# A graph transformer's dense part: projection by blocks, summed onto the turned base rows, with its weight on a semaphore of its own

## The chip, the cores and the metric

One Trainium2 chip, one of its cores. The metric is the device time of one execution in microseconds (us), as the median over several executions. The core's engines run side by side and meet only through semaphores: TensorE (matmuls and turns of 128x128 tiles, PE in the profile, its weight loads PEld), VectorE (DVE), ScalarE (ACT), GpSimd (POOL) and SyncE (SP), which here issues DMAs.

## The reference, cut to what matters

2500 nodes with 256 features go through a graph attention layer, a layer of eight experts, a graph transformer layer and a last expert layer. What is changed lies in the transformer layer, in float32:

```
attn = segment_sum(Vh[src] * a, dst)        # edges and one loop per node
h = attn @ Wo + bo
h = x + h                                   # x: the normalized rows
h = batch_norm(h, bn1_g, bn1_b)             # mean and variance over all nodes
h2 = relu(h @ W1 + b1) @ W2 + b2
h = batch_norm(h + h2, bn2_g, bn2_b)
```

## The kernel before

A program of nine phases, written by hand for each engine: every engine has one list of instructions in a fixed order, with waits on semaphores between them, and nothing reorders them but TensorE's own weight loads. The phase that matters here is `transformer_dense` (line 2205). Ahead of it the edges' messages have been summed into `acc`; after it comes `last_layer`.

The 2500 nodes are padded to 2560, twenty tiles of 128 (NT), and go in five blocks of four tiles (NB = 5, SUB = 4, TB = 512 nodes). 256 features are two slices of 128 (KB = 2). So "a bank" is 128 features by 512 nodes, one of ten (block, slice) pairs, `i = b * KB + kb`. Rows lie with nodes on the partitions, and have to be turned, by transposes of TensorE, into columns with features on the partitions before a product can use them. Products are made in three terms (high·high, high·low, low·high, line 168): ScalarE makes the high part (line 160), VectorE the low part (line 165).

Before, the phase goes step by step over all five blocks:

1. VectorE finishes the attention: some small operations up to line 2276, then for each block three large ones, lines 2286 to 2289, the second of which needs the block's rows of `v`, loaded by SyncE (line 2246). `attn_ready` counts blocks.
2. TensorE turns the ten banks of `attn` into `ps[0..3]` (line 2424), ScalarE makes the high part of each bank (line 160, `copied`), VectorE the low part (line 165, `lows_ready`), which frees the bank.
3. ScalarE has made the high parts of Wo, W1 and W2 ahead of that, once all ten small and large loads have landed (one semaphore, `loaded`). VectorE makes Wo's low part behind the fourth bank, those of W1 and W2 behind the tenth.
4. TensorE turns the base rows `s.xn` into `ps[4..7]` (line 2433), and ScalarE copies each bank to `mid` (line 2394).
5. TensorE makes the ten banks of the projection, six products each; VectorE adds bias and base to each (line 2353) and takes its statistics (line 2303).
6. VectorE aggregates the statistics (line 2310), ScalarE takes the root (line 2396, with a table load), VectorE normalizes bank by bank, ScalarE and VectorE split it, and TensorE starts the two feed-forward products. A second batch norm ends the phase.

Step 4's copies wait for all of `attn`, `mid` being laid over `acc`:

```
act.wait_ge(base_turned, i + 1)
if i == 0:
    act.wait_ge(attn_ready, NB)
act.activation(mid[:, i % KB, block_cols(i // KB)], ps[4 + i % 4][:, :], ACT.Copy).then_inc(base_copied, 1)
```

and the products for all copies (`pe.wait_ge(base_copied, NB * KB)`). SyncE's queue at the start of the phase is: five loads of `v`, the base rows' tiles 10 to 19, Wo, W1, W2, and seven vectors. GpSimd only clears old semaphores in this phase.

## Time and profile before

| | us |
|---|---|
| median of 3 runs | 2303.47 |
| lowest, highest | 2297.96, 2310.57 |
| profiled execution, its own time | 2296.5 |
| its span | 2294.8 |

Over the span VectorE is busy for 1644.1 us (72%), TensorE for 1597.4 (70%), GpSimd for 1451.8 (63%) and ScalarE for 834.9 (36%). `transformer_dense` runs from about 2010 to 2140 us of the span; the part up to its first batch norm ends near 2061. Times of rows are microseconds from the span's start. A row of a timeline has the start, the duration, the engine, the line, the operation and its operands, how many instructions of the kind it merges, and in brackets how long the engine had been idle and what ended that. The granted clock of TensorE (PEclk) is a share of 2.4 GHz: 1.00 is 2.4 GHz, 0.50 is 1.2 GHz.

### The profile page before, as it was taken

Reading aid. Unit: us, or ns where it says so; the run is one execution under the profiler, and the core shown is the slowest. Engines: PE = TensorE matmul, PEld = TensorE weight load, DVE = VectorE, ACT = ScalarE, POOL = GpSimd, SP = SyncE. Lnnn points to the kernel's source line nnn. Section 1 sums busy time; section 2 is a strip of 40 time slices with the busy share of each in tenths; the row PEclk is TensorE's granted clock in tenths of the full one; section 3 lists DMA queues with packets and bytes.
Section 4 is the critical chain, followed back from the end, with each engine's and each line's share of the span. In section 5 each row is a group of like instructions: output and inputs, shape, how many; then the busy total and the mean of one; then the engine's idle time right before and its main releaser. Section 6 shows DMA issues by size and latency. Waiting matters only on the chain. (4 is left out here: it accounts for less than half of the span.)

```text
span 2294.8 us, 38473 instructions
## 1 busy us (share of the span) xinstructions
PE 1597.4 (70%) x9905; PEld 1294.3 (56%) x9983; DVE 1644.1 (72%) x2687; ACT 834.9 (36%) x2138; POOL 1451.8 (63%) x1557
## 2 busy tenths in 40 slices
PE   5598136888756665397779995026788989749498
PEld 4477025566544444397667774024566666548387
DVE  6688834999754556777448889963688888586766
ACT  4365100000000002476223332043566777425554
POOL 4777777777777774628067777787777777600050
PEclk9699557999887777598879998567899999879799
DMA  5646644666433335245163667653666666330101
GB/s 163 219 131 219 210 142 144 217 205 207 125 106 106 106 107 157 102 159 157 57 193 108 201 215 255 208 182 108 199 208 214 215 208 198 102 93 1 47 10 36
DMA packets 132988, 346.47 MB, mean 151 GB/s; under 512 B 39881, under 2 KB 66521, under 8 KB 119347
## 3 DMA queue, kind: packets, MB, share of 16 engines
q0 software_dynamic: 66144, 180.94, 27.3%
q1 hardware_dynamic: 63407, 158.51, 19.6%
q10 hardware_dynamic: 3364, 6.16, 0.8%
q8 instruction: 31, 0.51, 0.1%
q14 instruction: 42, 0.34, 0.0%
HBM read 262.24 MB, written 83.28 MB: 151 GB/s over the span
## 5 line engine op out<-in xcount | busy, mean ns | idle before, releaser
L1355 DVE TENSOR_TENSOR ms_msg<-e_ring,ms_ps_w 128x1040 f32<-128x1040 f32 (+1 forms) x352 | 436.1, 1239 | 341.6 <-SPq L1280 338.1
L1374 PE MATMUL ms_ps_m<-ms_msg,ms_pick 128*128 128x260 f32 x1408 | 408.5, 448 | 196.5 <-DVE ms_msg L1355 113.1
L893 POOL DMA_INDIRECT e_ring<-table,e_index x465 | 440.2, 947 | 141.5 <-issue 137.2
L1374 PEld LDWEIGHTS ms_ps_m<-ms_msg,ms_pick 128*128 128x128 f32 x1408 | 303.9, 224 | 301.1 <-issue 247.2
L1374 PE MATMUL ms_ps_m<-ms_msg,all_xn 128*128 128x272 f32 x1408 | 378.9, 432 | 106.1 <-issue 80.8
L893 POOL DMA_INDIRECT e_ring<-table,l_index x369 | 350.4, 950 | 114.3 <-issue 109.9
L1374 PEld LDWEIGHTS ms_ps_m<-ms_msg,all_xn 128*128 128x128 f32 x1408 | 283.1, 208 | 201.7 <-issue 142.8
L935 POOL DMA_INDIRECT w_staged<-table,l_stage_index x256 | 266.3, 1040 | 86.6 <-issue 65.3
L768 PE MATMUL sc_ps_e<-sc_keys,sc_hot 125*128 125x100 bf16 (+1 forms) x3840 | 291.9, 230 | 21.3 <-DVE all_xn L713 18.4
L768 PEld LDWEIGHTS sc_ps_e<-sc_keys,sc_hot 125*128 125x128 bf16 x3840 | 256.2, 98 | 68.9 <-DVE all_xn L713 24.6
L670 ACT ACTIVATE sc_rows<-sc_ps_b 125x512 bf16<-125x512 f32 x320 | 173.1, 596 | 225.0 <-remote 99.8
L713 DVE TENSOR_REDUCE all_xn<-sc_ps_e 128x800 f32 (+1 forms) x240 | 235.8, 984 | 18.2 <-PE sc_ps_e L768 12.9
L1300 ACT ACTIVATE ms_ps_w<-all_xn 128x16 f32 x176 | 33.0, 187 | 562.8 <-DVE ms_msg L1355 562.2
L935 POOL DMA_INDIRECT e_ring<-table,e_stage_index x160 | 160.9, 1006 | 48.6 <-issue 44.2
L1350 DVE TENSOR_TENSOR all_acc<-all_acc,ms_ps_m 128x260 f32 (+1 forms) x352 | 148.4, 422 | 2.2 <-DVE all_acc L1350 1.3
L1341 DVE SCALAR_TENSOR_TENSOR ms_pick<-graph_dst_col,graph_tile_base,ms_ps_lane 128x512 f32<-128x512 f32 x176 | 130.2, 740 | 2.0 <-issue 1.5
L2696 POOL TENSOR_TENSOR all_xn<-all_xn,last_b 128x256 f32<-128x256 f32 x20 | 19.4, 1006 | 175.1 <-DVEq L2638 175.1
L1305 ACT ACTIVATE ms_gap<-graph_lane_row,ms_offset 128x128 f32<-128x128 f32 x352 | 119.8, 387 | 0.0
L756 PE MATMUL sc_ps_b<-sc_pair,sc_which 128*128 (+1 forms) x242 | 82.5, 401 | 46.0 <-DMA sc_pair<-src_pair 29.5
L708 DVE TENSOR_SCALAR sc_hot<-sc_rows,all_node_of 125x1024 bf16<-125x1024 bf16 x160 | 81.3, 509 | 35.6 <-PE sc_ps_e L768 30.9
L1313 ACT ACTIVATE all_xn<-ms_gap,ms_one 128x256 f32<-128x256 f32 x176 | 89.5, 508 | 0.0
L1341 DVE SCALAR_TENSOR_TENSOR all_xn<-graph_dst_col,graph_tile_base,ms_ps_lane 128x256 f32<-128x256 f32 x176 | 83.2, 473 | 0.3
(515 smaller groups left out, 2722.0 us busy)
## 6 DMA issues: line engine op xcount, KB each, us to landing
ahead<-w_staged SPq DMA_DIRECT2D x32, 1056.0 KB
e_ring<-ahead SPq DMA_DIRECT2D x32, 1056.0 KB
ahead<-e_ring SPq DMA_DIRECT2D x20, 1040.0 KB, 4.4
e_ring<-ahead SPq DMA_DIRECT2D x20, 1040.0 KB
e_ring<-table,e_index POOLq DMA_INDIRECT x465, 2.8
all_acc<-ahead SPq DMA_DIRECT2D x27, 256.0 KB, 3.3
ahead<-all_acc SPq DMA_DIRECT2D x27, 256.0 KB, 2.1
e_ring<-table,l_index POOLq DMA_INDIRECT x369, 2.8
```

The lines of the kernel that those rows point to most:

```text
L670: act.activation(rows[0:KEYS, q, half * HALF:(half + 1) * HALF], ps_b[(2 * q + half) % 4][0:KEYS, :], ACT.Copy).then_inc(rows_kept, 1)
L713: dve.tensor_reduce(edge[:, bass.ds(it * ITEM + sub * SL, SL), :], found, AX.X, ALU.max).then_inc(picked, 1)
L756: pe.matmul(ps_b[(2 * i + half) % 4][:, :], which[:, :], b[:, i, half * HALF:(half + 1) * HALF], start=True, stop=True).then_inc(spread, 1)
L768: mm = pe.matmul(ps_e[lane][:, t * SLOT:t * SLOT + C], hot[0:KEYS, q % HOTS, cols], keys[0:KEYS, part, :, :].rearrange("p g h -> p (g h)") ...
L893: pool.indirect_dma_start(out=g.ring[:, slot * QUAD + i // GT, i % GT, :], out_offset=None, in_=s.table[:, :], in_offset=bass.IndirectOffs ...
L935: pool.indirect_dma_start(out=stage.rows[:, b, t, :], out_offset=None, in_=s.table[:, :], in_offset=bass.IndirectOffsetOnAxis(ap=stage.ind ...
L1305: wide = act.activation(gap[:, t - OURS, :], s.lane_row[:, :], ACT.Abs, bias=offset[:, t:t + 1])
L1313: act.activation(pick[:, b, OURS:GT, :], gap[:, :, :], ACT.Relu, scale=-1.0, bias=one[:, 0:1]).then_inc(late_pick_ready, 1)
L1341: dve.scalar_tensor_tensor(out=pick[:, b, 0:OURS, :], in0=s.dst_col[:, bass.ds(group * GT, GT)][:, 0:OURS].unsqueeze(2).broadcast_to([P, O ...
L1350: dve.tensor_tensor(into, into, ps_m[(q - LATE) % DEPTH][:, 0:W], ALU.add).then_inc(added, 1)
L1355: dve.tensor_tensor(msg[:, b, :, 0:R].rearrange("p t (h o) -> p t h o", h=H), ring[:, bass.ds(slot, 1), :, :].rearrange("p a t (h o) -> p ...
L1374: mm = pe.matmul(ps_m[b][:, 0:W], pick[:, b, t, :], msg[:, b, t, :], start=t == 0, stop=t == GT - 1)
```

## The change

- The part up to the first batch norm goes block by block on TensorE, ScalarE and VectorE: while VectorE finishes the attention of a later block, an earlier one is turned, split, projected and gets its statistics. Each engine's new order is written out.
- TensorE turns the base rows of a block into the banks `ps[4..7]` with `start` on the first tile and no `stop`, and the projection's products are summed onto them (`first=False`). The separate copies of the base rows and VectorE's adds go. ScalarE brings a finished bank to `mid` with the bias (Identity, `keep_proj`), as many operations as the copies before.
- `mid` now lies over `attn`, block by block, and not over `acc`. All later uses of `mid` have the new index and are otherwise as before (left out below).
- Wo is loaded third on SyncE's queue, between the loads of `v` for blocks 1 and 2, on its own semaphore `o_in`. The other nine loads keep their places and `loaded`; ScalarE waits for them ahead of `keep_proj(0)`. W1's and W2's high parts move behind `keep_proj(2)`, their low parts behind `proj_statistics(2)`.

```diff
@@ -2212,7 +2212,7 @@
         attn = m.sb("attn", [P, NT, D])
         inv, loop = m.sb("inv", [P, NT, H]), m.sb("loop", [P, NT, H])
 
-        mid = acc[:, :, :].rearrange("p a w -> p (a w)")[:, 0:KB * NP].rearrange("p (k n) -> p k n", k=KB)
+        mid = attn[:, :, :].rearrange("p a d -> p (a d)").rearrange("p (b k t) -> p k b t", b=NB, k=KB)
 
         in_high, in_low = m.sb("in_high", [P, KB, NP], F32R), m.sb("in_low", [P, KB, NP], F32R)
@@ -2227,7 +2227,7 @@
         v_in = [m.sem(f"v_in{b}") for b in range(NB)]
         chain, loaded, attn_ready, turned, copied, lows_ready = (
             m.sem(n) for n in ("chain", "loaded", "attn_ready", "turned", "copied", "lows_ready"))
-        base_turned, base_copied, proj_ready, proj_added = (m.sem(n) for n in ("base_turned", "base_copied", "proj_ready", "proj_added"))
+        proj_ready, proj_kept, o_in = (m.sem(n) for n in ("proj_ready", "proj_kept", "o_in"))
         weight_highs, weight_lows, mid_high, mid_low = (m.sem(n) for n in ("weight_highs", "weight_lows", "mid_high", "mid_low"))
         stats_ready, moments_ready, var_ready, std_ready, normed = (m.sem(n) for n in ("stats_ready", "moments_ready", "var_ready", "std_ready", "normed"))
@@ -2241,11 +2241,14 @@
         with nc.Block() as block:
             @block.sync
             def _(sp):
+                (o, o_rows), late_loads = loads[0], loads[1:]
                 for b in range(NB):
                     tiles = slice(b * SUB, (b + 1) * SUB)
+                    if b == 2:
+                        sp.dma_start(o, o_rows, allow_slow_non_contiguous=True).then_inc(o_in, 16)
                     sp.dma_start(v[:, tiles, :, :].rearrange("p a h o -> p a (h o)"), node_view(s.table[b * TB:(b + 1) * TB, :])).then_inc(v_in[b], 16)
                 sp.dma_start(s.xn[:, LENT, :], node_view(s.normalized[LENT.start * P:LENT.stop * P, :])).then_inc(base_in, 16)
-                for dst, src in loads:
+                for dst, src in late_loads:
                     sp.dma_start(dst, src, allow_slow_non_contiguous=True).then_inc(loaded, 16)
 
             @block.gpsimd
@@ -2280,7 +2283,7 @@
                     dve.wait_ge(weight_highs, i + 1)
                     low_part(dve, low, value[:, :, :], high).then_inc(weight_lows, 1)
 
-                for b in range(NB):
+                def attention(b):
                     tiles, by_head = slice(b * SUB, (b + 1) * SUB), [P, SUB, H, O]
                     sums, own = rows[:, tiles, :, 0:O], v[:, tiles, :, 0:O]
                     link(dve.tensor_tensor(sums, sums, inv[:, tiles, :].unsqueeze(3).broadcast_to(by_head), ALU.mult))
@@ -2289,18 +2292,39 @@
                     link(dve.tensor_tensor(attn[:, tiles, :].rearrange("p a (h o) -> p a h o", h=H), own, sums, ALU.add))
                     dve.sem_inc(attn_ready, 1)
 
-                for i in range(NB * KB):
-                    b, kb = i // KB, i % KB
-                    if i == 4:
-                        low_weight(0)
-                    dve.wait_ge(copied, i + 1)
-                    low_part(dve, in_low[:, kb, block_cols(b)], ps[i % 4][:, :], in_high[:, kb, block_cols(b)]).then_inc(lows_ready, 1)
+                def lows(b):
+                    for kb in range(KB):
+                        i = b * KB + kb
+                        dve.wait_ge(copied, i + 1)
+                        low_part(dve, in_low[:, kb, block_cols(b)], ps[i % 4][:, :], in_high[:, kb, block_cols(b)]).then_inc(lows_ready, 1)
+
+                def statistics(b, d):
+
+                    dve.bn_stats(stats[:, d, b, :], mid[:, d, b, 0:min(TB, N - b * TB)]).then_inc(stats_ready, 1)
+
+                def proj_statistics(b):
+                    for d in range(KB):
+                        dve.wait_ge(proj_kept, b * KB + d + 1)
+                        statistics(b, d)
+
+                attention(0)
+                attention(1)
+                lows(0)
+                low_weight(0)
+                attention(2)
+                lows(1)
+                attention(3)
+                lows(2)
+                proj_statistics(0)
+                attention(4)
+                lows(3)
+                proj_statistics(1)
+                lows(4)
+                proj_statistics(2)
                 low_weight(1)
                 low_weight(2)
-
-                def statistics(b, d):
-
-                    dve.bn_stats(stats[:, d, b, :], mid[:, d, b * TB:min((b + 1) * TB, N)]).then_inc(stats_ready, 1)
+                proj_statistics(3)
+                proj_statistics(4)
 
                 def batch_norm(turn, values, gain, offset, behind):
 
...
@@ -2346,16 +2370,7 @@
                     for a in range(2 * g, 2 * g + 2):
                         dve.bn_stats(s.node_stats[:, a, :], s.x[:, a, :])
 
-                for i in range(NB * KB):
-                    b, d = i // KB, i % KB
-                    dve.wait_ge(proj_ready, i + 1)
-                    dve.wait_ge(base_copied, i + 1)
-                    dve.scalar_tensor_tensor(out=mid[:, d, block_cols(b)], in0=ps[4 + i % 4][:, :], scalar=w.bo[:, d:d + 1], in1=mid[:, d, block_cols(b)],
-                                             op0=ALU.add, op1=ALU.add).then_inc(proj_added, 1)
-                    dve.wait_ge(proj_added, i + 1)
-                    statistics(b, d)
-                dve.wait_ge(proj_added, NB * KB)
-                dve.wait_ge(loaded, 16 * len(loads))
+                dve.wait_ge(loaded, 16 * (len(loads) - 1))
                 batch_norm(0, mid, w.bn1_g[:, :], w.bn1_b[:, :], low_normed)
 
                 def low_hidden(b):
...
@@ -2380,24 +2395,39 @@
             def _(act):
                 act.wait_ge(loop_shifted, 1)
                 act.activation(loop[:, :, :], loop[:, :, :], ACT.Exp).then_inc(loop_ready, 1)
-                act.wait_ge(loaded, 16 * len(loads))
-                for high, value in ((o_high, w.o), (w1_high, w.w1), (w2_high, w.w2)):
+
+                def highs(b):
+                    for i in range(b * KB, (b + 1) * KB):
+                        act.wait_ge(turned, i + 1)
+                        high_part(act, in_high[:, i % KB, block_cols(b)], ps[i % 4][:, :]).then_inc(copied, 1)
+
+                def keep_proj(b):
+                    for d in range(KB):
+                        i = b * KB + d
+                        act.wait_ge(proj_ready, i + 1)
+                        act.activation(mid[:, d, b, :], ps[4 + i % 4][:, :], ACT.Identity, bias=w.bo[:, d:d + 1]).then_inc(proj_kept, 1)
+
+                highs(0)
+                act.wait_ge(o_in, 16)
+                high_part(act, o_high, w.o[:, :, :]).then_inc(weight_highs, 1)
+                highs(1)
+                highs(2)
+                act.wait_ge(loaded, 16 * (len(loads) - 1))
+                keep_proj(0)
+                highs(3)
+                keep_proj(1)
+                highs(4)
+                keep_proj(2)
+                for high, value in ((w1_high, w.w1), (w2_high, w.w2)):
                     high_part(act, high, value[:, :, :]).then_inc(weight_highs, 1)
-                for i in range(NB * KB):
-                    act.wait_ge(turned, i + 1)
-                    high_part(act, in_high[:, i % KB, block_cols(i // KB)], ps[i % 4][:, :]).then_inc(copied, 1)
-
-                for i in range(NB * KB):
-                    act.wait_ge(base_turned, i + 1)
-                    if i == 0:
-                        act.wait_ge(attn_ready, NB)
-                    act.activation(mid[:, i % KB, block_cols(i // KB)], ps[4 + i % 4][:, :], ACT.Copy).then_inc(base_copied, 1)
+                keep_proj(3)
+                keep_proj(4)
                 act.wait_ge(var_ready, 1)
                 act.activation(std[:, :], var[:, :], ACT.Sqrt).then_inc(std_ready, 1)
                 act.wait_ge(proj_ready, NB * KB)
                 for i in range(NB * KB):
                     act.wait_ge(normed, i + 1)
-                    high_part(act, in_high[:, i % KB, block_cols(i // KB)], mid[:, i % KB, block_cols(i // KB)]).then_inc(mid_high, 1)
+                    high_part(act, in_high[:, i % KB, block_cols(i // KB)], mid[:, i % KB, i // KB, :]).then_inc(mid_high, 1)
                 for b in range(NB):
                     for f in range(FB):
                         act.wait_ge(hidden_sum, b * FB + f + 1)
@@ -2410,38 +2440,53 @@
                 act.activation(std[:, :], var[:, :], ACT.Sqrt).then_inc(std_ready, 1)
                 act.wait_ge(scale_ready, 1)
                 for i in range(NB * KB):
-                    values = mid[:, i % KB, block_cols(i // KB)]
+                    values = mid[:, i % KB, i // KB, :]
                     act.activation(values, values, ACT.Identity, scale=scale[:, i % KB:i % KB + 1], bias=shift[:, i % KB:i % KB + 1]).then_inc(normed, 1)
 
             @block.tensor
             def _(pe):
-                for i in range(NB * KB):
-                    b, kb = i // KB, i % KB
+                def turn(b):
                     pe.wait_ge(attn_ready, b + 1)
-                    if i >= 4:
-                        pe.wait_ge(lows_ready, i - 3)
-                    for q in range(SUB):
-                        t = pe.transpose(ps[i % 4][:, q * P:(q + 1) * P], attn[:, b * SUB + q, kb * P:(kb + 1) * P], s.ident[:, :])
-                    t.then_inc(turned, 1)
-                for i in range(NB * KB):
-                    b, kb = i // KB, i % KB
-                    if i >= 4:
-                        pe.wait_ge(base_copied, i - 3)
+                    for kb in range(KB):
+                        i = b * KB + kb
+                        if i >= 4:
+                            pe.wait_ge(lows_ready, i - 3)
+                        for q in range(SUB):
+                            t = pe.transpose(ps[i % 4][:, q * P:(q + 1) * P], attn[:, b * SUB + q, kb * P:(kb + 1) * P], s.ident[:, :])
+                        t.then_inc(turned, 1)
+
+                def base(b):
+
                     if (b + 1) * SUB > LENT.start >= b * SUB:
                         pe.wait_ge(base_in, 16)
-                    for q in range(SUB):
-                        t = pe.transpose(ps[4 + i % 4][:, q * P:(q + 1) * P], s.xn[:, b * SUB + q, kb * P:(kb + 1) * P], s.ident[:, :])
-                    t.then_inc(base_turned, 1)
-                pe.wait_ge(base_copied, NB * KB)
-                pe.wait_ge(weight_lows, 1)
-                for i in range(NB * KB):
-                    b, d = i // KB, i % KB
+                    for d in range(KB):
+                        i = b * KB + d
+                        if i >= 4:
+                            pe.wait_ge(proj_kept, i - 3)
+                        for q in range(SUB):
+                            pe.matmul(ps[4 + i % 4][:, q * P:(q + 1) * P], s.xn[:, b * SUB + q, d * P:(d + 1) * P], s.ident[:, :],
+                                      is_transpose=True, start=q == 0, stop=False)
+
+                def projection(b):
+
                     pe.wait_ge(lows_ready, (b + 1) * KB)
-                    if i >= 4:
-                        pe.wait_ge(proj_added, i - 3)
-                    cols = slice(d * P, (d + 1) * P)
-                    split_products(pe, ps[4 + i % 4][:, :], [((o_high[:, kb, cols], o_low[:, kb, cols]), (in_high[:, kb, block_cols(b)], in_low[:, kb, block_cols(b)]))
-                                                             for kb in range(KB)]).then_inc(proj_ready, 1)
+                    if b == 0:
+                        pe.wait_ge(weight_lows, 1)
+                    for d in range(KB):
+                        cols = slice(d * P, (d + 1) * P)
+                        split_products(pe, ps[4 + (b * KB + d) % 4][:, :],
+                                       [((o_high[:, kb, cols], o_low[:, kb, cols]), (in_high[:, kb, block_cols(b)], in_low[:, kb, block_cols(b)]))
+                                        for kb in range(KB)], first=False).then_inc(proj_ready, 1)
+
+                turn(0)
+                base(0)
+                turn(1)
+                for b in range(NB):
+                    projection(b)
+                    if b + 1 < NB:
+                        base(b + 1)
+                    if b + 2 < NB:
+                        turn(b + 2)
 
                 def up(b):
                     pe.wait_ge(mid_low, (b + 1) * KB)
@@ -2462,7 +2507,7 @@
                         split_products(pe, ps[4 + i % 4][:, :], [((w2_high[:, f, cols], w2_low[:, f, cols]), (hidden_high[:, b % 2, f, :], hidden_low[:, b % 2, f, :]))
                                                                  for f in range(FB)]).then_inc(out_ready, 1)
 
-                pe.wait_ge(proj_added, NB * KB)
+                pe.wait_ge(proj_kept, NB * KB)
                 pe.wait_ge(weight_lows, 3)
                 for b in range(NB):
                     up(b)
```

## Rows read from the trace of the kernel before

**Rows 1.** The page: its first line.
```profile
span 2294.8 us, 38473 instructions
```

**Rows 2.** Windows of the stage: length, busy time of each engine (instructions), PEclk, DMA, GB/s.
```profile
2010.17:2034.18 24.01, 3.94 (x16) 3.13 (x16) 21.79 (x23) 4.80 (x8) 0.00 (x0) 0.52 0.74 222
2034.18:2043.50 9.32, 8.48 (x62) 8.51 (x63) 9.12 (x13) 6.59 (x13) 0.00 (x0) 0.76 0.00 0
2043.50:2060.83 17.33, 14.38 (x65) 11.41 (x63) 13.42 (x20) 2.97 (x5) 0.00 (x0) 1.00 0.00 1
```

**Rows 3.** Timeline of VectorE, 2014 to 2061 us.
```profile
2014.34 1.23 DVE L2286 TENSOR_TENSOR all_acc<-all_acc,dense_inv 128x1024 f32<-128x1024 f32 x1
...
2018.23 1.23 DVE L2286 TENSOR_TENSOR all_acc<-all_acc,dense_inv 128x1024 f32<-128x1024 f32 x1
...
2034.18 2.48 DVE L165 TENSOR_TENSOR dense_in_low<-dense_ps,dense_in_high 128x512 fp32r<-128x512 f32 x4
...
2039.33 1.88 DVE L165 TENSOR_TENSOR dense_in_low<-dense_ps,dense_in_high 128x512 fp32r<-128x512 f32 x3 [0.17 <-ACT dense_in_high L160]
...
2046.93 0.75 DVE L2353 SCALAR_TENSOR_TENSOR all_acc<-dense_ps,w_bo,all_acc 128x512 f32<-128x512 f32 x1 [3.45 <-PE dense_ps L174]
2047.72 0.69 DVE L2303 BATCH_NORM_STATS2 dense_stats<-all_acc 128x6 f32<-128x512 f32 x1
2048.33 0.73 DVE L2353 SCALAR_TENSOR_TENSOR all_acc<-dense_ps,w_bo,all_acc 128x512 f32<-128x512 f32 x1
...
2060.07 0.63 DVE L2303 BATCH_NORM_STATS2 dense_stats<-all_acc 128x6 f32<-128x452 f32 x1
2060.83 0.44 DVE L2310 BATCH_NORM_AGGREGATE dense_moments<-dense_stats 128x2 f32<-128x30 f32 x2
```

**Rows 4.** Timeline of ScalarE in the same stretch.
```profile
2029.64 0.63 ACT L160 ACTIVATE dense_o_high<-w_o 128x512 fp32r<-128x512 f32 x1 [17.34 <-DMA w_bn_b<-L_gnn_bn_b]
2030.18 1.99 ACT L160 ACTIVATE dense_w_high<-w_w 128x1024 fp32r<-128x1024 f32 x2
2032.07 2.03 ACT L160 ACTIVATE dense_in_high<-dense_ps 128x512 fp32r<-128x512 f32 x4
...
2040.17 5.01 ACT L2394 ACTIVATE all_acc<-dense_ps 128x512 f32<-128x512 f32 x10
2045.20 1.28 ACT L2396 ACT_TABLE_LOAD   x1
```

**Rows 5.** Timeline of TensorE in the stage and at the feed-forward's start.
```profile
2018.20 1.97 PE L2424 MATMUL dense_ps<-all_ident,dense_attn 128*128 128x128 f32 x8 [8.89 <-DVEq L2290]
...
2039.43 4.53 PE L2433 MATMUL dense_ps<-all_ident,all_xn 128*128 128x128 f32 x40
2045.24 0.50 PE L174 MATMUL dense_ps<-dense_in_high,dense_o_high 128*128 128x512 f32 x1 [1.27 <-ACT all_acc L2394]
...
2066.42 0.63 PE L174 MATMUL dense_ps<-dense_in_low,dense_w_high 128*128 128x512 f32 x1
2066.84 0.63 PE L174 MATMUL dense_ps<-dense_in_high,dense_w_low 128*128 128x512 f32 x1
```

**Rows 6.** Windows around TensorE's turns and products; columns as in rows 2.
```profile
2035.00:2038.00 3.00, 2.98 (x14) 3.00 (x15) 3.00 (x6) 1.35 (x3) 0.00 (x0) 0.50 0.00 0
2039.40:2043.96 4.56, 4.56 (x42) 4.33 (x40) 4.09 (x5) 4.56 (x10) 0.00 (x0) 1.00 0.00 0
2043.96:2045.24 1.28, 0.01 (x2) 0.01 (x1) 0.00 (x0) 1.26 (x4) 0.00 (x0) 1.00 0.00 0
2045.24:2059.20 13.96, 13.91 (x60) 11.18 (x60) 11.96 (x18) 1.24 (x1) 0.00 (x0) 1.00 0.00 1
```

**Rows 7.** Timeline of SyncE's queue: the issue of Wo's load.
```profile
2014.33 3.67 SPq L2249 DMA_DIRECT2D w_o<-L_gnn_Wo  x1
```

**Rows 8.** DMA issues at the phase's start: KB each, median us to landing.
```profile
dense_v<-table SPq DMA_DIRECT2D x5, 528.0 KB, 5.9
...
w_o<-L_gnn_Wo SPq DMA_DIRECT2D x1, 256.0 KB, 10.2
```

More of the change, by code:

```diff
@@ L2322, in batch_norm @@
                         for kb in range(KB if turn == 0 else 0):
[L2323 removed]
+                            dve.tensor_scalar(values[:, kb, b, :], values[:, kb, b, :], scale[:, kb:kb + 1], shift[:, kb:kb + 1],
                                               ALU.mult, ALU.add).then_inc(normed, 1)
@@ L2331, in low_normed @@
                         dve.wait_ge(mid_high, b * KB + kb + 1)
-                        low_part(dve, in_low[:, kb, block_cols(b)], mid[:, kb, block_cols(b)], in_high[:, kb, block_cols(b)]).then_inc(mid_low, 1)
+                        low_part(dve, in_low[:, kb, block_cols(b)], mid[:, kb, b, :], in_high[:, kb, block_cols(b)]).then_inc(mid_low, 1)
                 def add_back(b):
@@ L2371, in _ @@
                     dve.wait_ge(out_ready, i + 1)
-                    dve.scalar_tensor_tensor(out=mid[:, d, block_cols(b)], in0=ps[4 + i % 4][:, :], scalar=w.b2[:, d:d + 1], in1=mid[:, d, block_cols(b)],
+                    dve.scalar_tensor_tensor(out=mid[:, d, b, :], in0=ps[4 + i % 4][:, :], scalar=w.b2[:, d:d + 1], in1=mid[:, d, b, :],
                                              op0=ALU.add, op1=ALU.add).then_inc(out_added, 1)
@@ L2478, in _ @@
                         for kb in range(KB):
-                            t = pe.transpose(ps[g % 4][:, a * D + kb * P:a * D + (kb + 1) * P], mid[:, kb, (2 * g + a) * P:(2 * g + a + 1) * P], s.ident[:, :])
+                            t = pe.transpose(ps[g % 4][:, a * D + kb * P:a * D + (kb + 1) * P], mid[:, kb, (2 * g + a) // SUB, (2 * g + a) % SUB * P:((2 * g + a) % SUB + 1) * P], s.ident[:, :])
                     t.then_inc(back_turned, 1)
```

1 line of the change is left out of this document (removed).

## Prediction, made before the changed kernel ran

> **What bounds the kernel now.** I read the page for the span first [rows 1]. Its chain of waits goes back only to 2141 us and says nothing of the dense stage, so I cut that stage into windows [rows 2]: 2010.17 is the first DMA issue, 2034.18 the end of the attention arithmetic, 2043.50 the last low part, 2060.83 the start of the first batch norm's aggregation. VectorE is busy for 21.8 of 24.0 us, 9.1 of 9.3 and 13.4 of 17.3; TensorE for 3.9, 8.5 and 14.4. The stage is VectorE's, apart from one hole. VectorE's timeline [rows 3] shows the hole: the aggregate starts at 2060.83 straight behind VectorE's own statistics, and the only long wait before it is 3.45 us at 2046.93, for the first projection. That wait starts with ScalarE's ten copies of the base rows (5.01 us from 2040.17 [rows 4]), behind which TensorE starts its products at 2045.24 [rows 5]. After 2046.93 VectorE needs an add and a statistic per bank, ten times. So whatever moves 2060.83 moves the end: batch norm, both dense layers and the last layer follow in a row, their code unchanged but for the addresses of mid. Times below are written short (14.34 is 2014.34).
>
> **The change, part by part.**
>
> *Removed from VectorE:* the ten adds of bias and base. Add to statistic is 47.72 − 46.93 = 0.79 us, statistic to next add 48.33 − 47.72 = 0.61 [rows 3]. Ten adds are some 7.8 us. The 3.45 us wait goes too if something else fills it.
>
> *VectorE's new length, if it never waits:* attention(0) starts at 14.34 as before. Five blocks took 34.18 − 14.34 = 19.84, at 3.89 a block (18.23 − 14.34), 0.39 of it a stall between blocks [rows 3]. Ten low parts and the three of the weights took 43.50 − 34.18 = 9.32, less a wait of 0.17 at 39.33: 9.15 [rows 2, 3]. Statistics: nine steps of 0.61 and, for the last, 60.83 − 60.07 = 0.76: 6.25 [rows 3]. The sum 19.84 + 9.15 + 6.25 = 35.24 puts the aggregate at 49.58 and not at 60.83: 11.25 earlier. Without the 0.39 stall it would be 11.6, and with 0.2 for small gaps of the low parts 11.8; I take 11.3.
>
> *Does VectorE wait?* I walk the new order, with TensorE's eight turns of a block at 0.91 fast (4.53 / 40 × 8 [rows 5]) and 1.97 slow [rows 5], twelve products at 2.78 fast (13.91 / 60 × 12 [rows 6]) and 5.1 slow (0.42 to 0.43 apart at 66.42 and 66.84 [rows 5]), ScalarE's part of a bank at 0.51 in a row (2.03 / 4) and 0.63 alone [rows 4].
> - TensorE: turn(0) 18.2, base(0) 20.2, turn(1) 22.1 to 24.1, all at the low clock, projection(0) from 24.1. Before, turns without a break ran at 0.50 through 35 to 38 and at 1.00 from 39.4 [rows 6]. Here TensorE has no break from 18.2 on, so I take the low level up to the first two products of projection(0) and the fast one behind them.
> - VectorE: lows(0) 22.1, low_weight(0) 23.4, attention(2) 24.0 to 27.9, lows(1) to 29.1, attention(3) to 33.0, lows(2) to 34.3, statistics(0) to 35.5, attention(4) to 39.4, lows(3) to 40.6, statistics(1) to 41.9, lows(4) to 43.1, statistics(2) to 44.3, two weight lows to 46.7, statistics(3) to 47.9, statistics(4) to 49.3.
> - Against it: projection(0) 24.1 to 27.3, base(1), turn(2) to 29.1, projection(1) 29.2 to 32.0, base(2), turn(3) 33.1 to 34.1, projection(2) 34.3 to 37.1, base(3) 38.0, turn(4) 39.4 to 40.4, projection(3) 40.7 to 43.5, base(4) 44.4, projection(4) to 47.2. ScalarE: highs(4) by 41.3, keep_proj(2) 42.1, two weight highs 44.2 (1.99 [rows 4]), keep_proj(3) 45.3, keep_proj(4) by 47.9.
> Everything VectorE asks for is there; the tightest is the last statistic, which wants its bank at 48.5 and has it at 47.9: 0.6 us of slack. TensorE's extra order costs nothing under that cover. If the cover is gone, each microsecond by which TensorE's last block is late beyond 0.6 is a microsecond lost.
>
> *Moved to ScalarE:* the base copies become keep_proj, ten again, of the same 128x512 shape; hidden by VectorE in the schedule above. The table load of 1.28 us at 45.20 [rows 4] now follows keep_proj(4): 47.9 to 49.2, while the aggregate itself begins at 49.6 and the root waits for it. Hidden; only an excess over that would count.
>
> *Turning onto the bank of the products.* No row shows a turn followed by products in one bank. Below: nothing, the number of TensorE instructions stays at 140 (80 turns, 60 products). Above: the first product behind the turns began 0.06 after ScalarE's last copy ended (40.17 + 5.01 to 45.24 [rows 4, 5]) and took 0.50, so even a whole product's time a change of kind, 0.5, over the last four changes (turn(4), projection(3), base(4), projection(4)) would be 2.0, of which 1.4 passes the 0.6 of slack. I take the nearest row, the 0.06, and so nothing; 1.4 stays as the bound.
>
> *Wo on its own semaphore.* Before, ScalarE's first high part waits until 29.64 for the last small load [rows 4]. Left so, low_weight(0) would hold VectorE from 23.4 to 30.3: 6.9 us. Now Wo goes out third on SyncE's queue, at about 11.4. It needs to be there at 21. In the old place it took 10.2 us and its issue 3.67, on a queue that held the loads of v and of the base rows [rows 7, 8]; with 10.2 again it lands at 21.6, o_high ends at 22.3, in time for 23.4. The five loads of v land within 5.9 us as a median [rows 8] and are pushed back by one issue and 256 KB; the earliest pushed one is v(2), issued at 12.1 at the soonest, wanted at 25.3. If the 3.67 us of issue moved with Wo, v(2) would still go out at 15.1. The base rows slide by as little, wanted at 32. The other loads (29.64) are asked for by keep_proj(0), which cannot start before highs(2), at 29.9: nothing.
>
> *A rule against this change.* The turns granted the fast clock here: the stretch of the base rows, nothing but turns, ran at 1.00 from 39.4, forty of them in 4.53 us [rows 5, 6]. The Trainium skill ("TensorE: Matmul & The Clock Gate", Part 4: PE-mode transpose) says that the fast clock doesn't engage for transpose mode, as it is not counted as busy; the trace disagrees on this shape, yet with turns spread between products the rule could still bite. By the row the gain is 11.3; by the rule, second rival below.
>
> **The sum.** Profiled execution: 2296.5 − 11.3 = 2285.2, span 2283.5. That execution lies 7 us under the median of the runs shown; I take the same 11.3 off the median: 2303.5 − 11.3 = 2292.2. A measurement of this kernel tells about 0.5% (11.5 us) from no change, its three runs spreading over 12.6; the gain stands right on that line.
>
> **The rivals.**
> 1. *Forecast*, VectorE never waits for long: 2292.2, between 10 and 12 us gained. For it: rows 2 and the walk. 0.68.
> 2. *Turns stay at the low clock, products fast.* 1.97 + 1.97 + 2.78 = 6.7 us a block, more than TensorE's share in my walk: turn(4) ends at 44.2, lows(4) begins at 45, projection(4) ends at 51.7, one part on ScalarE and the last statistic put the aggregate at 53.2: gain 7.6, time 2295.9. Against it: 39.4 to 43.96 at 1.00 [rows 6]. A clock that falls in the 1.4 us before turn(4) and comes back costs about 1 us; the idle 1.28 us at 43.96 kept 1.00 [rows 6]. 0.13.
> 3. *Wo late.* If it landed at 24.5, its old time (14.33 + 10.2 [rows 7, 8]), low_weight(0) would start at 25.2 and not 23.4: gain 9.5, time 2294. Against it: the ten tiles of base rows and three loads of v that stood ahead of it are now behind. 0.08.
> 4. *The other side: the whole stage at the low clock.* Five blocks of 1.97 + 1.97 + 5.1 = 9.04 from 18.2 end at 63.4, ScalarE and the statistic at 64.9: 4.1 us later than before, 2307.6. It decides as soon as TensorE's last block ends past 59.4. Before, the products all lay in one stretch at 1.00; now they are strung between waits, which speaks for it; that TensorE would be busy without a break and so raise its clock speaks against it, as at 35 to 39.4. 0.05.
> 5. *The change is no change:* VectorE's floor is not what sets the aggregate, time within 2 us of before. The wait of 3.45 us could return at keep_proj, for the products of the last block come one after another. 0.06, 2302.
>
> **How the numbers follow.** Range: the noise of a median, ±6, around 2292.2, with 2 and 3 inside and 4 and 5 left out: 2283 to 2300. Faster by over 0.5%: a little over half of case 1, little of the rest: 0.40. Slower by over 0.5%: only if several switches cost microseconds: 0.04. The rest, 0.56.
>
> **What would show it.** Right: aggregate at 2049 to 2050.5; no VectorE wait over 0.5 us after 2014; windows of TensorE from 2025 at 1.00; no row of line 2353; o_high by 2022.3. Wrong: a wait for proj_kept or copied at lows(4) or the last statistics (rival 2), at low_weight(0) (rival 3), a granted clock of 0.50 past 2030 (rival 4), or a distance from aggregate to end that is no longer 2294.8 − 2060.83 = 234.0 us.

## The result

The changed kernel's median is 2290.2 us over 7 executions (2283.1 to 2291.9), against 2303.4 before. The two medians are 13.2 us apart; the forecast was 11.3 less and 2292.2 us. The ratio on record is 0.9936, with a 95% interval from 0.9921 to 0.995. It is not the quotient of the two medians, which is 0.9943, and would be 14.7 us, 11.5 to 18.2 by the interval. A second measurement (after_again, below) gave 0.9943, from 0.9922 to 0.9964, and medians 12.9 us apart.

The profiled execution took 2290.2 us itself:

```profile
span 2288.5 us, 38521 instructions
```

The span is 6.3 us shorter than in [rows 1], and the gain can't be read from it. Attention(0) starts 5.5 us later in this execution than before, at 2019.82 where [rows 3] has 2014.34, though the instructions ahead of it are the same. So the stage is read by itself, as the distance from attention(0)'s start to the batch norm's aggregate: 2054.55 − 2019.82 = 34.73 us after, 2060.83 − 2014.34 = 46.49 before, 11.76 less. From the aggregate to the end it is 233.95 us after and 233.97 before.

VectorE's timeline (start, duration, engine, line, operation, operands, count, and idle time before it) answers to [rows 3]. Line 2289 is what was line 2286:

```profile
2019.82 1.23 DVE L2289 TENSOR_TENSOR all_acc<-all_acc,dense_inv 128x1024 f32<-128x1024 f32 x1
...
2027.99 1.29 DVE L165 TENSOR_TENSOR dense_in_low<-dense_ps,dense_in_high 128x512 fp32r<-128x512 f32 x2 [0.53 <-DVE dense_attn L2292]
2029.19 0.68 DVE L165 TENSOR_TENSOR dense_o_low<-w_o,dense_o_high 128x512 fp32r<-128x512 f32 x1
...
2046.24 1.27 DVE L2303 BATCH_NORM_STATS2 dense_stats<-dense_attn 128x6 f32<-128x512 f32 x2
...
2049.82 2.34 DVE L165 TENSOR_TENSOR dense_w_low<-w_w,dense_w_high 128x1024 fp32r<-128x1024 f32 x2
2052.08 2.36 DVE L2303 BATCH_NORM_STATS2 dense_stats<-dense_attn 128x6 f32<-128x512 f32 x4
2054.55 0.44 DVE L2334 BATCH_NORM_AGGREGATE dense_moments<-dense_stats 128x2 f32<-128x30 f32 x2
```

The adds are gone, and so is the wait of 3.45 us. The one idle time left is 0.53 us at 2027.99. It is no wait for another engine's new work: ScalarE had made the high parts by 2026.29, and the kernel before idles for the same 0.53 us at the same place, behind the attention of block 1 (at 2022.51; it is the prediction's stall of 0.39). What causes it stays open. Where the profile of before showed all ten statistics behind all low parts, they now come in pairs between other work, as at 2046.24, up to the last four.

ScalarE's timeline, answering to [rows 4]:

```profile
2024.83 0.60 ACT L160 ACTIVATE dense_in_high<-dense_ps 128x512 fp32r<-128x512 f32 x1 [7.05 <-PE dense_ps L2455]
...
2026.18 0.62 ACT L160 ACTIVATE dense_o_high<-w_o 128x512 fp32r<-128x512 f32 x1
...
2051.73 0.69 ACT L2408 ACTIVATE dense_attn<-dense_ps,w_bo 128x512 f32<-128x512 f32 x1 [0.74 <-PE dense_ps L174]
2053.09 0.69 ACT L2408 ACTIVATE dense_attn<-dense_ps,w_bo 128x512 f32<-128x512 f32 x1 [0.67 <-PE dense_ps L174]
2053.79 1.28 ACT L2426 ACT_TABLE_LOAD   x1
2055.28 0.20 ACT L2426 ACTIVATE dense_std<-dense_var 128x2 f32<-128x2 f32 x1 [0.20 <-DVEq L2337]
```

The two small gaps at 2051.73 and 2053.09 are the ones to look at: ScalarE waits for TensorE's last products. Its last copy ends at 2053.09 + 0.69 = 2053.78. VectorE's last four statistics end at 2052.08 + 2.36 = 2054.44, and the last one takes 0.63, as at 2060.07 in [rows 3]; so it began at 2053.81, 0.03 us behind ScalarE's copy. The aggregate at 2054.55 rests on both engines, with next to nothing between them.

TensorE's windows (length, busy time of each engine, PEclk, DMA, GB/s), answering to [rows 6], and its timeline, answering to [rows 5]:

```profile
2023.60:2025.60 2.00, 1.92 (x9) 1.92 (x10) 1.85 (x2) 0.60 (x1) 0.00 (x0) 0.50 1.09 358
2025.60:2027.50 1.90, 1.37 (x9) 1.13 (x7) 1.82 (x2) 1.12 (x2) 0.00 (x0) 0.78 1.10 350
2027.50:2029.50 2.00, 1.09 (x8) 0.86 (x8) 1.51 (x3) 1.08 (x2) 0.00 (x0) 1.00 1.11 354
2029.60:2033.20 3.60, 3.18 (x8) 2.53 (x9) 3.53 (x4) 0.00 (x0) 0.00 (x0) 0.53 1.04 258
2033.40:2053.00 19.60, 18.73 (x109) 15.52 (x107) 19.02 (x25) 10.47 (x17) 0.00 (x0) 1.00 0.01 1
```

```profile
2023.68 1.97 PE L2455 MATMUL dense_ps<-all_ident,dense_attn 128*128 128x128 f32 x8 [8.89 <-DVEq L2293]
2025.44 1.52 PE L2467 MATMUL dense_ps<-all_ident,all_xn 128*128 128x128 f32 x8
2027.57 1.09 PE L2455 MATMUL dense_ps<-all_ident,dense_attn 128*128 128x128 f32 x8 [0.60 <-DVEq L2293]
2030.02 0.76 PE L174 MATMUL dense_ps<-dense_in_high,dense_o_high 128*128 128x512 f32 x1 [1.36 <-DVE dense_o_low L165]
...
2034.12 0.40 PE L174 MATMUL dense_ps<-dense_in_high,dense_o_low 128*128 128x512 f32 x1
2034.36 1.04 PE L2467 MATMUL dense_ps<-all_ident,all_xn 128*128 128x128 f32 x8
2035.23 1.04 PE L2455 MATMUL dense_ps<-all_ident,dense_attn 128*128 128x128 f32 x8
2036.02 0.47 PE L174 MATMUL dense_ps<-dense_in_high,dense_o_high 128*128 128x512 f32 x1
```

TensorE had been idle for 8.89 us before 2023.68. The clock rises while it has done nothing but turns since then; it falls again behind the idle time before 2030.02, and from 2033.4 to the last product it is 1.00.

SyncE's queue and the landings, answering to [rows 7, 8]:

```profile
2016.65 0.50 SPq L2248 DMA_DIRECT2D w_o<-L_gnn_Wo  x1
...
2020.65 4.28 SPq L2252 DMA_DIRECT2D w_w<-L_gnn_W  x2
```

```profile
dense_v<-table SPq DMA_DIRECT2D x5, 528.0 KB, 6.2
...
w_o<-L_gnn_Wo SPq DMA_DIRECT2D x1, 256.0 KB, 5.2
```

Wo's issue takes 0.50 us and not 3.67, and Wo lands after 5.2 us and not 10.2. The long issue now stands with W1 and W2 (4.28 for the two, 3.58 of it for the first): both times it is the load issued right behind the base rows, and does not belong to Wo.

### The profile page after: what moved, and what is told of

Read it like the earlier page. It is cut to its first block and busy times, and to the rows that moved or that the text cites. A ratio compares the mean times of both kernels' runs of the same rounds, so it can differ in the third digit from the quotient of the medians.

```text
span 2288.5 us, 38521 instructions
## 1 busy us (share of the span) xinstructions
PE 1600.8 (70%) x9983; PEld 1289.9 (56%) x9983; DVE 1636.0 (71%) x2677; ACT 836.4 (37%) x2138; POOL 1452.6 (63%) x1557
## 3 DMA queue, kind: packets, MB, share of 16 engines
q1 hardware_dynamic: 63407, 158.51, 19.8%
## 5 line engine op out<-in xcount | busy, mean ns | idle before, releaser
L1374 PE MATMUL ms_ps_m<-ms_msg,ms_pick 128*128 128x260 f32 x1408 | 402.7, 442 | 205.5 <-DVE ms_msg L1355 120.9
L1374 PEld LDWEIGHTS ms_ps_m<-ms_msg,ms_pick 128*128 128x128 f32 x1408 | 298.6, 220 | 309.4 <-issue 257.5
L756 PE MATMUL sc_ps_b<-sc_pair,sc_which 128*128 (+1 forms) x320 | 100.2, 398 | 33.1 <-DMA sc_pair<-src_pair 25.9
```

The lines of the kernel that those rows point to most:

```text
L756: pe.matmul(ps_b[(2 * i + half) % 4][:, :], which[:, :], b[:, i, half * HALF:(half + 1) * HALF], start=True, stop=True).then_inc(spread, 1)
L1374: mm = pe.matmul(ps_m[b][:, 0:W], pick[:, b, t, :], msg[:, b, t, :], start=t == 0, stop=t == GT - 1)
```

## Experiments

Each kernel has a profile, so each has its stage length, which repeats to some 0.3 us, while a time scatters by several. "Stage" is attention(0)'s start to the aggregate, as above. Ratios are against the kernel before on the same chip. Its median was 2302.7 us beside after_again and the three kernels below it, 2310.2 beside before_again, base4_twice, base2_twice and lows_on_pool, and 2299.4 beside the last two, so medians of different groups don't compare.

| kernel | stage, us | expected | median, us | ratio (95%) |
|---|---|---|---|---|
| before | 46.49 | | 2303.4 | |
| before_again | 46.83 | 46.5 | 2308.7 | 1.0002 (0.9985 to 1.002) |
| after | 34.73 | 35.2 | 2290.2 | 0.9936 (0.9921 to 0.995) |
| after_again | 34.70 | 34.7 | 2289.8 | 0.9943 (0.9922 to 0.9964) |
| wo_with_rest | 41.10 | 41.3 | 2295.1 | 0.9969 (0.9953 to 0.9984) |
| summed_by_step | 44.83 | 44.5 | 2300.5 | 0.9994 (0.9981 to 1.0006) |
| blocks_unsummed | 42.56 | 42.5 | 2297.2 | 0.9974 (0.9959 to 0.9989) |
| base4_twice | 35.56 | 35.4 to 35.5 | 2288.4 (one) | |
| base2_twice | 34.69 | 34.7 | 2291.3 (one) | |
| lows_on_pool | 37.88 | 33.5 | 2298.8 | 0.9949 (0.9928 to 0.997) |
| pool_late | 33.55 | 33.5 | 2285.5 | 0.9931 (0.9916 to 0.9945) |
| attention_first | 35.24 | 34.7 | 2291.3 | 0.995 (0.9935 to 0.9966) |

**after_again: the changed kernel unedited.**

> The changed kernel once more, nothing edited. The stage is measured as the distance from the start of attention(0) to the start of the first batch norm's aggregation: 46.49 us before (2014.34 to 2060.83), 34.73 us after (2019.82 to 2054.55). Theory (the change gives what this stage gives and nothing else): 34.7 again within 0.3, and a time 11.8 us under the kernel before, ratio 0.9949. Rival (something ahead of the stage or behind it also got shorter, as the first ratio of 0.9936 would have it): a ratio of 0.9936 or less again, 14.7 us.

The stage repeated to 0.03 us. Its ratio, 0.9943, lies nearer to the 0.9949 of the stage's 11.8 us than the first did, and its interval holds both theories. The next kernel speaks to the rival from the other side: the phases ahead scatter by themselves.

**before_again: the kernel before unedited.**

> The kernel before once more, nothing edited, to see what two equal kernels show. Theory (the profiled execution's 5.5 us between the two kernels' starts of attention(0), 2014.34 and 2019.82, is scatter of the phases ahead): a ratio of 1.000 within 0.001, a stage of 46.5, and attention(0) anywhere from 2012 to 2022. Rival (the changed kernel's earlier phases differ): 2014 to 2015 again here, and 2019 to 2020 in every kernel built from the changed one.

Equal kernels gave 1.0002 within 0.002. Attention(0) started at 2020.21 here and at 2014.34 in the first profile of the same kernel; in the kernels built from the changed one it started at 15.9, 17.4, 17.7, 18.5, 19.6, 19.8, 20.1, 20.4, 21.0 and 21.7. So the 5.5 us lie within the scatter of the earlier phases.

**wo_with_rest: Wo back in its place.**

```diff
-                    if b == 2:
-                        sp.dma_start(o, o_rows, allow_slow_non_contiguous=True).then_inc(o_in, 16)
...
-                for dst, src in late_loads:
+                for dst, src in loads:
...
-                act.wait_ge(o_in, 16)
+                act.wait_ge(loaded, 16 * len(loads))
```

> Wo's load goes back behind the base rows and onto the semaphore of the other nine loads. Theory (Wo's own semaphore keeps VectorE from waiting): ScalarE gets Wo 15.3 us after attention(0) starts (2029.64 - 2014.34 before), its high part takes 0.63, so Wo's low part starts at 16.0 and not at 9.4: 6.6 us more, a stage of 41.3, a time 6.6 over the changed kernel. Rival (Wo is hidden anyway, VectorE has other work): 34.7, no change in the time.

ScalarE's row of Wo's high part and VectorE's of its low part:

```profile
2031.01 0.63 ACT L160 ACTIVATE dense_o_high<-w_o 128x512 fp32r<-128x512 f32 x1 [8.63 <-DMA w_bn_b<-L_gnn_bn_b]
```

```profile
2031.67 0.69 DVE L165 TENSOR_TENSOR dense_o_low<-w_o,dense_o_high 128x512 fp32r<-128x512 f32 x1 [6.30 <-ACT dense_o_high L160]
```

VectorE stood for 6.30 us for a 0.69 us operation. The stage is 41.10, 6.4 over the changed kernel, and the median 5.3 over after_again's on the same chip. A load that was harmless in the old order is worth half of the gain in the new one.

The run puts back two things at once, the place in the queue and the semaphore shared with the other nine loads. Wo was issued at 2015.82 and landed 10.4 us later, at 2026.2; ScalarE stood until 2031.01 for the last small load, as its row says. VectorE would have been free for Wo's low part at 2025.3, and with a high part of 0.63 us behind the landing it would have waited until 2026.9. So by this estimate about 1.6 of the 6.4 us belong to the place and 4.8 to the shared semaphore; neither was run by itself.

**summed_by_step: the sum in the bank without the block order.**

```diff
+                for b in range(NB):
+                    attention(b)
+                lows(0)
...
+                for b in range(NB):
+                    proj_statistics(b)
...
+                for b in range(NB):
+                    turn(b)
+                for b in range(NB):
+                    base(b)
+                    projection(b)
```

> The base rows are still summed in the bank, but all engines go step by step over the five blocks again. Theory (block order and sum in the bank are both needed; without the block order TensorE's base turns and products stand alone at the end): turns of attn end 25.1 after attention(0) starts as before, then 5 x (0.8 + 2.78) = 17.9, ScalarE 0.7, a last statistic 0.76: a stage of 44.5, 2.0 less than before and 9.7 more than after. Rival (the removed adds alone are the gain): VectorE's own sum, 34.7 to 36. The base copies and adds are gone in it.

VectorE's last rows:

```profile
2062.18 0.70 DVE L2303 BATCH_NORM_STATS2 dense_stats<-dense_attn 128x6 f32<-128x512 f32 x1 [0.68 <-ACT dense_attn L2402]
2064.43 0.63 DVE L2303 BATCH_NORM_STATS2 dense_stats<-dense_attn 128x6 f32<-128x452 f32 x1 [1.55 <-ACT dense_attn L2402]
2065.79 0.63 DVE L2303 BATCH_NORM_STATS2 dense_stats<-dense_attn 128x6 f32<-128x452 f32 x1 [0.72 <-ACT dense_attn L2402]
2066.53 0.44 DVE L2328 BATCH_NORM_AGGREGATE dense_moments<-dense_stats 128x2 f32<-128x30 f32 x2
```

Each statistic waits for a bank, 1.55 and 0.7 us in turns: TensorE's 3.6 us a block sets the end, and the 7.8 us of adds taken from VectorE turned into waiting. The stage is 1.7 under before; the time doesn't tell it from before.

**blocks_unsummed: the block order without the sum in the bank.**

```diff
-                        dve.wait_ge(proj_kept, b * KB + d + 1)
+                        dve.wait_ge(proj_ready, i + 1)
+                        dve.wait_ge(base_copied, i + 1)
+                        dve.scalar_tensor_tensor(out=mid[:, d, b, :], in0=ps[4 + i % 4][:, :], scalar=w.bo[:, d:d + 1], in1=mid[:, d, b, :],
+                                                 op0=ALU.add, op1=ALU.add).then_inc(proj_kept, 1)
...
-                                      is_transpose=True, start=q == 0, stop=False)
...
-                                        for kb in range(KB)], first=False).then_inc(proj_ready, 1)
+                                        for kb in range(KB)]).then_inc(proj_ready, 1)
```

> Block order as in the changed kernel, but base rows turned into the bank, copied by ScalarE, products with a bank of their own start, and bias and base added by VectorE, as before (the weight lows one place earlier, so that VectorE has work while a bank comes free). Theory (VectorE's sum sets the stage, and the ten adds are 7.8 us of it): 34.7 + 7.8 = 42.5 as the floor, up to 44 with waits for banks; a time 8 to 9 over the changed kernel, 3 to 4 under the kernel before. Rival (the overlap is the gain and the adds hide behind TensorE): 35 to 37.

VectorE in the middle of it:

```profile
2046.50 0.74 DVE L2311 SCALAR_TENSOR_TENSOR dense_attn<-dense_ps,w_bo,dense_attn 128x512 f32<-128x512 f32 x1
2047.28 0.69 DVE L2303 BATCH_NORM_STATS2 dense_stats<-dense_attn 128x6 f32<-128x512 f32 x1
2047.89 0.73 DVE L2311 SCALAR_TENSOR_TENSOR dense_attn<-dense_ps,w_bo,dense_attn 128x512 f32<-128x512 f32 x1
```

Add and statistic are back at 0.78 and 0.61 us, and no row of VectorE between 2028 and the aggregate has an idle time. 42.56 is the changed kernel's 34.7 plus ten adds. Each half alone gives little, 1.7 and 3.9 us; the two together give 11.8.

**base4_twice and base2_twice: where TensorE has slack.** Eight spare turns are put ahead of base(4), or of base(2); base() writes over them.

```diff
+                    if b + 1 == 4:
+                        pe.wait_ge(base_in, 16)
+                        spare_turns(b + 1)
```

> Eight spare turns into block 4's banks, ahead of base(4), overwritten by it: 0.8 us more of TensorE's work in the last block, nothing on another engine. Theory (ScalarE's last copy ends at 2053.78 and the last statistic starts there, so TensorE's chain ends with no slack): a stage of 34.73 + 0.7 to 0.8 = 35.4 to 35.5. Rival (the 0.6 us of slack of the walk): 34.8 to 34.9.

> The same eight spare turns, but ahead of base(2). Theory (in the middle TensorE has slack): a stage of 34.7, at most 0.1 more. Rival (TensorE's chain is tight all through the stage): 35.5.

VectorE's end in base4_twice:

```profile
2049.64 1.84 DVE L2303 BATCH_NORM_STATS2 dense_stats<-dense_attn 128x6 f32<-128x512 f32 x3
2052.20 0.63 DVE L2303 BATCH_NORM_STATS2 dense_stats<-dense_attn 128x6 f32<-128x452 f32 x1 [0.72 <-ACT dense_attn L2408]
2052.94 0.44 DVE L2334 BATCH_NORM_AGGREGATE dense_moments<-dense_stats 128x2 f32<-128x30 f32 x2
```

A wait of 0.72 us appears ahead of the last statistic, and the stage is 0.83 longer. So at the end nothing is left between TensorE and VectorE.

In base2_twice the stage is 34.69, but its execution asks less than the edit was meant to. TensorE's rows from turn(1) to base(1):

```profile
2027.83 1.28 PE L2455 MATMUL dense_ps<-all_ident,dense_attn 128*128 128x128 f32 x8 [0.21 <-DVEq L2293]
2030.28 0.47 PE L174 MATMUL dense_ps<-dense_in_high,dense_o_high 128*128 128x512 f32 x1 [1.17 <-DVE dense_o_low L165]
...
2033.14 1.04 PE L2467 MATMUL dense_ps<-all_ident,all_xn 128*128 128x128 f32 x8
```

Projection(0) ran at 1.00 and took 2.86 us, where the changed kernel's took 4.34 (2030.02 to 2034.36), though TensorE's instructions are the same up to there. So even with the spare turns, which took 0.87, base(2) began 18.94 us after attention(0) (at 2039.03), and in the changed kernel 19.06 (at 2038.88). The two profiles show that 1.5 us lost at projection(0) cost nothing, and that 0.87 lost ahead of base(2) cost nothing; both together were not seen.

**attention_first: only VectorE's order.**

```diff
-                proj_statistics(0)
                 attention(4)
                 lows(3)
-                proj_statistics(1)
                 lows(4)
+                proj_statistics(0)
+                proj_statistics(1)
                 proj_statistics(2)
```

> The changed kernel with VectorE's order altered alone: attention(4), lows(3) and lows(4) ahead of all statistics, nothing on GpSimd. Theory (VectorE's sum binds as well as TensorE's end): TensorE gets 1.2 us of slack, VectorE's sum stays: a stage of 34.7. Rival A (only TensorE's end binds): 33.5. Rival B (TensorE's or ScalarE's waits in the new order cost something): 35 to 37.

```profile
2046.20 1.29 DVE L165 TENSOR_TENSOR dense_in_low<-dense_ps,dense_in_high 128x512 fp32r<-128x512 f32 x2 [0.44 <-ACT dense_in_high L160]
```

35.24: VectorE's sum stayed, and a wait of 0.44 us for ScalarE's high part came in ahead of lows(4), which the statistics had covered. ScalarE's last copy ended 32.7 us after attention(0) instead of 34.0, and that bought nothing. With base4_twice it says that VectorE and TensorE bind together at the end.

**lows_on_pool: W1's and W2's low parts on GpSimd.**

```diff
+                for i, (low, value, high) in enumerate(((w1_low, w.w1, w1_high), (w2_low, w.w2, w2_high))):
+                    pool.wait_ge(weight_highs, i + 2)
+                    low_part(pool, low, value[:, :, :], high).then_inc(pool_lows, 1)
...
                 keep_proj(0)
+                high_part(act, w1_high, w.w1[:, :, :]).then_inc(weight_highs, 1)
```

> W1's and W2's low parts move from VectorE to GpSimd, idle in this phase; ScalarE makes their high parts behind keep_proj(0) and keep_proj(1); VectorE takes all statistics behind lows(4), so attention(4) starts 1.2 us earlier. Theory (VectorE's sum and TensorE's last blocks bind together): VectorE's sum falls by 2.34 to 32.4, TensorE's end by 1.2 to 33.5, so a stage of 33.5. Rival A (VectorE alone binds): 32.4. Rival B (GpSimd slows VectorE or is late itself: some 4 us for each of its two operations by the 1.0 us of a 128x256 add before): over 34.7, or a later start of the feed-forward.

VectorE's attention rows, GpSimd's two rows, TensorE's turn(4), and two windows (PEclk third from the end):

```profile
2034.64 1.22 DVE L2292 TENSOR_TENSOR all_acc<-all_acc,dense_inv 128x1024 f32<-128x1024 f32 x1
...
2039.73 1.97 DVE L2292 TENSOR_TENSOR all_acc<-all_acc,dense_inv 128x1024 f32<-128x1024 f32 x1
...
2042.99 3.26 DVE L2295 TENSOR_TENSOR dense_attn<-dense_v,all_acc 128x1024 f32<-128x1024 f32 x1
```

```profile
2037.41 3.20 POOL L165 TENSOR_TENSOR dense_w_low<-w_w,dense_w_high 128x1024 fp32r<-128x1024 f32 x1 [29.05 <-ACT dense_w_high L160]
2042.46 2.71 POOL L165 TENSOR_TENSOR dense_w_low<-w_w,dense_w_high 128x1024 fp32r<-128x1024 f32 x1 [1.85 <-ACT dense_w_high L160]
```

```profile
2046.36 1.09 PE L2453 MATMUL dense_ps<-all_ident,dense_attn 128*128 128x128 f32 x8 [2.59 <-DVEq L2296]
```

```profile
2043.80:2046.30 2.50, 0.00 (x0) 0.00 (x0) 2.44 (x1) 0.00 (x0) 1.37 (x1) 1.00 0.00 0
2048.00:2052.00 4.00, 4.00 (x12) 3.11 (x12) 4.00 (x8) 1.98 (x4) 0.00 (x0) 0.57 0.00 0
```

The theory failed and rival B held. VectorE's large operations of the attention took 1.22 us at 2034.64, before GpSimd's first operation, and 1.97 and 3.26 us where they began while a GpSimd operation ran; both ended 1.1 us behind GpSimd's end (2040.61 and 2045.17), as if they had waited for it. That is 2.8 us. Behind it came a second cost: with nothing to turn, TensorE idled for 2.59 us, through 2043.80 to 2046.30, and from 2048 to 2052 its granted clock was 0.57 on average, against 1.00 after. Projection(3) took 4.44 us (2047.73 to 2052.17) where it took 2.91 in the changed kernel (2046.37 to 2049.28), 1.5 more. The two costs account for the miss: pool_late, below, has the same work without them and a stage of 33.55, and 33.55 + 2.8 + 1.5 = 37.85. Two stalls in a row, the second one on an engine that the edit doesn't touch.

**pool_late: the same with GpSimd started later.** ScalarE's high parts of the weights stay behind keep_proj(2).

> As lows_on_pool (W1's and W2's low parts on GpSimd, all statistics behind lows(4)), but ScalarE makes the weights' high parts behind keep_proj(2) as in the changed kernel, so GpSimd starts when VectorE's large SBUF-to-SBUF adds of the attention are over. Theory (in lows_on_pool it was those adds that lost time beside GpSimd, 1.97 and 3.26 us for 1.23, and then TensorE's clock in the wait): low parts out of PSUM and statistics keep their 0.6 us, VectorE's sum is 32.4, TensorE's chain ends at 33.5: a stage of 33.5, 1.2 under the changed kernel. Rival (GpSimd slows any VectorE work): over 34.7 again.

```profile
2048.95 4.74 POOL L165 TENSOR_TENSOR dense_w_low<-w_w,dense_w_high 128x1024 fp32r<-128x1024 f32 x2 [39.17 <-ACT dense_w_high L160]
```

```profile
2047.51 5.56 DVE L2306 BATCH_NORM_STATS2 dense_stats<-dense_attn 128x6 f32<-128x512 f32 x9
2053.80 0.63 DVE L2306 BATCH_NORM_STATS2 dense_stats<-dense_attn 128x6 f32<-128x452 f32 x1 [0.72 <-ACT dense_attn L2406]
```

Beside GpSimd's 4.74 us VectorE's nine statistics took 5.56, 0.61 each, as always. In lows_on_pool the low parts out of PSUM had kept their time beside GpSimd too, 1.29 us for two at 2038.52. Only the large SBUF-to-SBUF operations had suffered. The stage is 33.55, 1.15 under the changed kernel, now with a wait of 0.72 for TensorE's last bank. Against attention_first, which has the same order of VectorE but for the weights, it is 1.69. By the stage it is the shortest of all; its ratio of 0.9931 can't be told from the changed kernel's 0.9936.

## Why the prediction came out as it did

- *VectorE's sum sets the stage.* Right. 35.24 was forecast and 34.73 measured, 0.5 less: low parts and weights 8.87 for 9.15, statistics 6.06 for 6.25, attention 19.80 for 19.84. The prediction had a larger gain in view, 11.8, if the 0.39 stall went away; 11.76 was measured, and the stall stayed. The ten adds as 7.8 us were confirmed by blocks_unsummed (42.56 − 34.73 = 7.83).
- *VectorE never waits.* Right for the changed kernel, but only just. The step that missed is the slack at the end: 0.6 us in the walk, 0.03 in the profile. TensorE's last twelve products took 2.98 from the first's start at 2050.07 to the last's end at 2053.05, where I took 2.78 by the mean step, and projection(3) had started 0.2 later than in the walk, so the last keep_proj came 0.4 later; VectorE was 0.2 earlier. base4_twice shows that the margin was spent. That it cost nothing was luck of a few tenths. The walk also leaves out the 0.39 stall that the sum has; VectorE's shorter parts made up for it.
- *TensorE's clock in the walk.* Missed. I let TensorE run without a break from turn(0) on, at the low level up to the second product of projection(0) and fast behind it. It was fast for turn(1) (1.09 us) already, so turn(1) ended early and TensorE stood for Wo's low part; behind those 1.36 us the first eight products were at the low level. Projection(0) took 4.3 us and not 3.2. It cost nothing, since VectorE waited for nothing behind it; base2_twice, where it took 2.86, has the same stage.
- *Turning onto the bank costs nothing.* Right, to about 0.1 us: product to turn is 0.24 us (2034.12 to 2034.36) and the next product follows the eight turns of turn(2) by 0.79, the pace of turns. The first product of a group takes 0.32 to the next one (2050.07 to 2050.39) and the others 0.23; that is half of the 0.2 by which the last twelve were late.
- *Wo.* Right on its worth, 6.9 forecast and 6.4 measured, for the place and the semaphore together. I let it land at 21.6 by its old 10.2 us; it landed 5.2 us after its issue, before ScalarE was free of highs(0). The wait was never near.
- *The table load hides.* Right, 2053.79 to 2055.07, with the root at 2055.28.
- *Rival 2, turns at the low clock.* Refuted. In the window from 2027.5, TensorE stood at 1.00 having done only turns. The Trainium skill ("TensorE: Matmul & The Clock Gate", Part 4: PE-mode transpose) holds that turns don't count as busy in the same way and that the fast clock doesn't engage for them. For these float32 turns the trace disagrees a second time. The Trainium skill (the same page, Part 1, "A second HAM failure mode: psum-queue depth-cycling") also tells of a kernel whose clock goes down and up because TensorE idles briefly between groups of matmuls. That was seen in lows_on_pool (2.59 us idle, then 0.57) and at the first products here (0.60 and 1.36 idle, then 0.53), but not in base2_twice (0.21 and 1.17 idle, then 1.00).
- *Rivals 3, 4 and 5* didn't occur. The sign of rival 4, a clock of 0.50 past 2030, is 15.7 us after attention(0), 2035.5 in this execution; the low stretch ended by 2033.4. 4's and 5's premise, that TensorE's blocks end the stage, does hold for summed_by_step.
- *The size.* The stage gave 11.76 us, a ratio of 0.9949. The medians moved by 13.2 and 12.9 us, and the two ratios would be 14.7 and 13.1; both intervals reach 0.9949, the first only just. The other kernels follow the stage too: against after_again, stages longer by 6.4, 7.9 and 10.1 us went with medians longer by 5.3, 7.4 and 10.7. Whether 1 to 3 us more come from somewhere else stays open; no profile shows them, and from the aggregate to the end the profiles lie between 232.7 and 235.0 us without order.

## What to carry to other kernels

When a stage is one engine's sum plus one hole, add up that engine's own instructions in the new order: it gave each stage here within some 0.5 us as long as nobody made it wait. Taking work from that engine and reordering the others belong together; each alone gave a seventh and a third of the gain. Without the block order VectorE, freed of its adds, waits for TensorE's banks; with the block order alone it still has the adds to do. And before an idle engine is given work, ask what runs beside it at that moment: the same two operations cost 3.2 us at one place and saved 1.15 at another.

## What the runs showed of the hardware

- In lows_on_pool, with GpSimd and VectorE both on float32 SBUF-to-SBUF tensor operations of 128x1024, VectorE's lost time when it began second: 1.97 and 3.26 us for 1.23. One that had begun 0.3 us before GpSimd's, at 2037.15, took its 1.23. VectorE's low parts out of PSUM and, in pool_late, its statistics kept their 0.6 beside GpSimd. GpSimd's own took 3.20 and 2.71 us in lows_on_pool, and 4.74 for two beside the statistics.
- Of TensorE's clock: an idle stretch of 1.28 us before [rows 6] kept 1.00, one of 1.36 us behind another of 0.60 didn't. The same instructions came out both ways. In the changed kernel, after_again, base4_twice and attention_first the clock had risen before turn(1) (1.09 us for its eight turns), and projection(0) began at 1.2 GHz and took 4.3 to 4.4 us. In base2_twice, lows_on_pool and pool_late it rose during turn(1) or behind it (1.28 to 1.92 us), and projection(0) ran at 2.4 GHz and took 2.8 to 2.9. So one profile is not enough to price a stretch with such gaps.
- A DMA issue stretched to some 3.6 us moved from Wo's load to the first of W1 and W2 when Wo's moved forward, and back to Wo's in wo_with_rest (3.88): each time it is the load right behind the base rows. Why that one is long stays open.
